# First keys placed in three parts ahead of the small loads, scales made a batch further ahead, search slots that signal from their last operations

## The diff under test

Three things change. SyncE places the keys of batches 2 and 3, 4 and 5, and 6 and 7 in three calls of 16 issues each and issues all small loads behind them; GpSimd prepares the last two batches of keys both in its first step. In the attentions attn0, attn1 and attn3, GpSimd makes the scale of batch b+3 ahead of the split of batch b+2, where before it made that of b+2 in the same step. In the search, the four MATCH_REPLACE8 of the last round each signal `topk` by themselves, where before VectorE waited for the last and then issued a bare signal; the wait for `psel` moves ahead of the second MAX8; and the weights of the very last slot are made by VectorE, with the same three operations that GpSimd had.

```diff
             sp.wait_ge(k0_zero, 2)
             place_first(2, HB, k0_pair)
+            sp.wait_ge(k0_late, 2)
+            sp.wait_ge(k0_zero, 3)
+            sp.wait_ge(k0_wiped, 2)
+            place_first(HB, HB + 2, k0_half)
+            sp.wait_ge(k0_late, HB)
+            place_first(HB + 2, B, k0_rest)
             for part in range(NPART):
...
-            sp.wait_ge(k0_late, HB)
-            sp.wait_ge(k0_zero, 3)
-            sp.wait_ge(k0_wiped, 2)
-            place_first(HB, B, k0_half)
...
                 def step(b, p, has):
-                    if has(2):
-                        scale_of(ph, b + 2, p)
...
                     if has(1):
                         bring_values(ph, b + 1, 1 - p)
-                    if layer is None and b < 2:
-                        split_late(HB + 2 + b)
+                    if layer is None and b == 0:
+                        split_late(HB + 2)
+                        split_late(HB + 3)
+                    if has(3):
+                        scale_of(ph, b + 3, 1 - p)
                     if has(2):
                         split(ph, b + 2, p)
...
                 bring_values(ph, 0, 0)
+                if layer is not None:
+                    scale_of(ph, 2, 0)
                 split(ph, 1, 1)
...
+                    scale_of(ph, 2, 0)
                 straight(step, LAG, LAG)
...
+                    if ph == "attn0" and b == HB + 2:
+                        pe.wait_ge(k0_rest, 16 * PLACES)
...
+                                if rnd == 0 and j == 1:
+
+                                    hold(dve, s["psel"], of(at, "psel", b, g + 1 - 2))
                                 found[j] = own.mark(dve.max(v8[:, r, j, rnd, :], src[:, r, j, :]))
                         between(g, rnd, 0)
                         if b is not None:
-                            if rnd == 0:
-
-                                hold(dve, s["psel"], of(at, "psel", b, g + 1 - 2))
                             for j in range(GH):
                                 if j % 2 == 0:
                                     need_alone(found[j + 1])
-                                taken[j] = own.mark(dve.match_replace(sel[:, r, j, :], v8[:, r, j, rnd, :], src[:, r, j, :],
-                                                                      TAKEN))
+                                ins = dve.match_replace(sel[:, r, j, :], v8[:, r, j, rnd, :], src[:, r, j, :], TAKEN)
+                                if rnd < ROUNDS - 1:
+                                    taken[j] = own.mark(ins)
+                                else:
+                                    ins.then_inc(s["topk"], 1)
                         between(g, rnd, 1)
-                    if b is not None:
-                        need(taken[-1])
-                        dve.sem_inc(s["topk"], 1)
...
                         search(b if has(0) else None, g, between)
+                        if (b, g) == (B - 1, NG - 1):
+                            last_weights(b, g)
```

More of the change, by code:

```diff
@@ L58 @@
 ATTN0 = {k: n for k, n in ATTN.items() if k not in ("onT_ps", "onT", "o_ps")}
-TOPK = {**{k: n for k, n in ATTN.items() if k not in ("sx", "p")}, "qb": 2, "q_up": 2, "qst": 2, "ss": NG, "topk": NG, "sd": NG, "sk": NG, "ex": NG, "psel": NG}
+TOPK = {**{k: n for k, n in ATTN.items() if k not in ("sx", "p")}, "qb": 2, "q_up": 2, "qst": 2, "ss": NG, "topk": NG * GH, "sd": NG, "sk": NG, "ex": NG, "psel": NG}
 BIT = dict(h0=1, var=1, rstd=1, xn=1, xnT_ps=1, xnT=1, gu_ps=1, gate=1, h=1, hqT_ps=1, hqT=1, dn_ps=1, x=1)
@@ L316, in build @@
         k0_late_upper, k0_late = sem("k0_late_upper"), sem("k0_late")
-        k0_pair, k0_half = sem("k0_pair"), sem("k0_half")
+        k0_pair, k0_half, k0_rest = sem("k0_pair"), sem("k0_half"), sem("k0_rest")
         k0_masked = sem("k0_masked")
@@ L360, in build @@
         dve_own, act_own, pool_own = sem("dve_own"), sem("act_own"), sem("pool_own")
-        held = sem("held")
         stored = sem("stored")
@@ L385, in hold @@
             eng.wait_ge(what, value)
-            if not isinstance(value, int):
-                eng.sem_inc(held, 1)
         def straight(step, lead, lag, first=0):
@@ L644, in shift @@
                 def shift(b, g):
-                    pool.wait_ge(s["topk"], of(at, "topk", b, g + 1))
+                    pool.wait_ge(s["topk"], of(at, "topk", b, GH * (g + 1)))
                     if not (isinstance(b, int) and b == 0):
@@ L664, in step @@
                         b1, g1, k1 = slot(b, g, 1)
-                        if has(k1):
+                        k1_pool = has(k1) and (b1, g1) != (B - 1, NG - 1)
+                        if k1_pool:
                             shift(b1, g1)
@@ L1720, in bitffn @@
                 act.wait_ge(k0_half, 16 * PLACES)
+                act.wait_ge(k0_rest, 16 * PLACES)
                 straight(step, 2, 2)
@@ L2189, in search, with last_weights @@
                                     need_alone(found[j + 1])
-                                taken[j] = own.mark(dve.match_replace(sel[:, r, j, :], v8[:, r, j, rnd, :], src[:, r, j, :],
-                                                                      TAKEN))
-                        between(g, rnd, 1)
-                    if b is not None:
-                        need(taken[-1])
-                        dve.sem_inc(s["topk"], 1)
+                                ins = dve.match_replace(sel[:, r, j, :], v8[:, r, j, rnd, :], src[:, r, j, :], TAKEN)
[3 more added lines that the diff above has]
+                                    ins.then_inc(s["topk"], 1)
+                        between(g, rnd, 1)
+                def last_weights(b, g):
+                    dve.wait_ge(s["psel"], of(at, "psel", b, g))
+                    dve.wait_ge(s["topk"], of(at, "topk", b, GH * (g + 1)))
+                    dve.wait_ge(s["pt_ps"], of(at, "pt_ps", b, g + 1 - 4))
+                    dve.tensor_tensor(p_sb[:, g, :, :], ss[:, g % 2, :, :],
+                                      v8[:, g % 2, :, 0, 0:1].to_broadcast([P, GH, P]), ALU.subtract).then_inc(s["sd"], 1)
+                    dve.tensor_scalar(sel[:, g % 2, :, :], sel[:, g % 2, :, :], TAKEN, None, ALU.is_equal)\
+                       .then_inc(s["sk"], 1)
+                    dve.wait_ge(s["ex"], of(at, "ex", b, g + 1))
+                    dve.wait_ge(s["sk"], of(at, "sk", b, g + 1))
+                    dve.tensor_tensor(p_sb[:, g, :, :], p_sb[:, g, :, :], sel[:, g % 2, :, :], ALU.mult)\
+                       .then_inc(s["psel"], 1)
                 def step(b, p, has):
```

## What the kernel has to compute

```python
x = x + L0_xattn(layernorm(x), ctx)              # heads cut from x and ctx, no projections
x = x + L0_ffn(layernorm(x))                     # ternary weights, quantized activations
x = x + L1_xattn(layernorm(x), ctx)              # projected q, k, v and output
x = x + L1_ffn(layernorm(x))                     # 8 experts, top 2, capacity
x = x + L2_xattn(layernorm(x), ctx)              # softmax over the 32 best keys only:
#   topk_scores, idx = lax.top_k(scores, 32); w = softmax(topk_scores); out = w @ V[idx]
x = x + L2_ffn(layernorm(x))                     # experts choose tokens
x = x + L3_xattn(layernorm(x), ctx)              # projected, with a temperature
x = x + L3_ffn(layernorm(x))                     # 8 experts, top 2

def _layernorm(x, axis=-1, eps=1e-05):
    m = jnp.mean(x, axis=axis, keepdims=True)
    v = jnp.var(x, axis=axis, keepdims=True)
    return (x - m) / jnp.sqrt(v + eps)
```

## Baseline

| what | value |
|---|---|
| median of 3 runs | 788.73 us (787.98 to 792.06) |
| the profiled execution, and its span | 788.94 us, 787.1 us |
| DVE busy (VectorE) | 584.7 us (74%) |
| PE busy (TensorE) | 606.1 us (77%) |
| ACT busy (ScalarE) | 508.7 us (65%) |
| POOL busy (GpSimd) | 293.6 us (37%) |
| chain that ended last, by engine | DVE 45%, PE 33%, ACT 7%, POOL 5%, SPq 5% |
| L2190 MATCH_REPLACE8, 512 of them | 135.6 us busy, 278 ns each |
| L2181 MAX8, 512 of them | 110.8 us busy, 279 ns each |

### Profiler output for the unedited kernel

How to read it: one execution, slowest core, us unless ns; L and a number is a source line. 1 busy time by engine, 2 the same in 40 slices (tenths; PEclk the granted TensorE clock), 3 DMA queues, 4 the chain that set the end, 5 groups by cost and what they waited for, 6 DMA issues and landing times.

```text
span 787.1 us, 16026 instructions
## 1 busy us (share of the span) xinstructions
PE 606.1 (77%) x5148; PEld 495.6 (63%) x5148; DVE 584.7 (74%) x2609; ACT 508.7 (65%) x1101; POOL 293.6 (37%) x372
## 2 busy tenths in 40 slices
PE   6676878699889678777777643533987898999998
PEld 6454533466689566666666522322885666999998
DVE  7885889678735999999999999678547786333332
ACT  6574745578646787888878732210856887787785
POOL 5742210343124667777677674420004340000000
PEclk9897989799989998999999955565998999999999
DMA  4234504643200000000000110000060000000000
GB/s 135 27 34 78 185 27 92 171 93 50 54 2 1 2 1 1 2 2 2 1 1 2 49 52 9 0 0 1 2 214 1 2 1 2 5 5 8 4 5 8
DMA packets 36513, 26.19 MB, mean 33 GB/s; under 512 B 11158, under 2 KB 29646, under 8 KB 36431
## 3 DMA queue, kind: packets, MB, share of 16 engines
q1 hardware_dynamic: 36431, 25.18, 13.3%
HBM read 19.92 MB, written 3.67 MB: 30 GB/s over the span
## 4 chain that ended last, share of the span: by engine, by line
DVE 45%; PE 33%; ACT 7%; POOL 5%; SPq 5%; issue 4%; DMA 0%; DVEq 0%; POOLq 0%; ACTq 0%
DVE sb_shared L2190 17%; DVE sb_v L2181 13%; PE bank L1259 7%; PE bank L1267 7%; SPq L444 3%; SPq L437 2%; POOL sb_q_st L610 2%; DVE sb_p_sb L2053 2%; PE bank L946 2%; PE bank L1076 2%; POOL sb_q_st L607 2%; ACT sb_qb L1500 2%; ACT sb_p_sb L1541 2%; DVE sb_shared L2341 1%; DVE sb_ec_top L2338 1%
## 5 line engine op out<-in xcount | busy, mean ns | idle before, releaser
L2190 DVE MATCH_REPLACE8 sb_shared<-sb_v,sb_shared 128x128 f32<-128x128 f32 x512 | 135.6, 278 | 0.0
L2181 DVE MAX8 sb_v<-sb_shared 128x8 f32<-128x128 f32 x512 | 110.8, 279 | 2.9 <-ACT sb_shared L1632 0.2
L584 POOL TENSOR_TENSOR sb_rstd<-sb_ve,sb_minus_half 128x1 f32<-128x1 f32 x48 | 26.7, 557 | 213.5 <-DVE sb_ve L1878 207.9
L1105 PE MATMUL bank<-sb_w,sb_hT 128*128 128x128 f32 x512 | 71.9, 285 | 31.9 <-ACT sb_id_rep L1641 31.9
L1105 PEld LDWEIGHTS bank<-sb_w,sb_hT 128*128 128x128 f32 x512 | 65.2, 198 | 36.1 <-ACT sb_hT L1610 35.6
L1736 ACT ACTIVATE sb_k_part<-bank,sb_b_col 128x128 f32<-128x128 f32 x256 | 70.8, 390 | 26.6 <-PE bank L1259 26.3
L2045 DVE TENSOR_REDUCE sb_mx<-bank 128x4 f32<-128x512 f32 x96 | 65.5, 682 | 14.1 <-PE bank L855 13.9
L2286 DVE SCALAR_TENSOR_TENSOR sb_x_res<-bank,sb_gates,sb_x_res 128x128 f32<-128x128 f32 x64 | 22.4, 351 | 72.0 <-PE bank L1267 72.0
L1076 PE MATMUL bank<-sb_ctx_tok,sb_w 128*128 128x128 f32 x512 | 71.8, 286 | 1.7 <-DVE sb_x_res L2090 1.7
L1547 ACT COPY sb_pt_sb<-bank 128x512 f32<-128x512 f32 x96 | 56.9, 592 | 21.8 <-PE bank L946 19.8
L2053 DVE TENSOR_TENSOR sb_p_sb<-bank,sb_mx 128x512 f32<-128x512 f32 x96 | 65.9, 687 | 5.0
(11 more groups left out here) (326 smaller groups left out, 1411.3 us busy)
## 6 DMA issues: line engine op xcount, KB each, us to landing
sb_w<-in_L_ffn_w SPq DMA_DIRECT2D x16, 256.0 KB, 5.2
sb_k_st<-key_parts SPq DMA_DIRECT2D x64, 64.0 KB
sb_w<-in_L_ffn_W SPq DMA_DIRECT2D x16, 256.0 KB, 4.3
key_parts<-sb_k_part SPq DMA_DIRECT2D x6, 512.0 KB, 8.5
sb_k_part<-key_parts SPq DMA_DIRECT2D x4, 512.0 KB, 7.5
sb_k_st<-sb_k_part SPq DMA_DIRECT2D x16, 64.0 KB
sb_w<-in_L_ffn_W_down SPq DMA_DIRECT2D x2, 456.0 KB
sb_w<-in_L_ffn_W_up SPq DMA_DIRECT2D x1, 682.0 KB
```

The source lines that it names most:

```text
L1105: ins = pe.matmul(Y_BANK[1][:, 0:D], hT[:, e % 2, c, :], w2[:, e, c, :], start=(c == 0), stop=(c == NC - 1))
L2181: found[j] = own.mark(dve.max(v8[:, r, j, rnd, :], src[:, r, j, :]))
L2190: taken[j] = own.mark(dve.match_replace(sel[:, r, j, :], v8[:, r, j, rnd, :], src[:, r, j, :], TAKEN))
```

## Timing with the edit

The edit saved 2.4% of the run time.

The kernel after the change takes 770.47 us, the median of 4 runs (769.20 to 770.85), against 789.07 us for the kernel before in its 4 runs (787.98 to 792.06). The ratio is 0.9761, with a 95% interval of 0.9731 to 0.9792, so 18.6 us are gone. The profiled execution took 770.65 us, with a span of 768.9 us.

What follows compares the result with a forecast made beforehand. VectorE was taken to set the pace of every stage the change touches. 788.7 less 24.5 us (7.5, 11, 5 and 1) is 764; with 3 us kept back the forecast was 767 us, range 760 to 777.

Steps and rivals of the forecast that it cites:

- The keys: First attention: VectorE's 7.96 us wait for batch 4 goes once its keys are placed before the small loads, -7.5 us.
- near 85: First attention: small loads end near 85 us, still ahead of their first reader, which VectorE reaches at about 90.
- The scales: VectorE's 16 waits for GpSimd's scale, 16.9 us: made one batch earlier it is in time; two thirds counted, -11 us.
- a price: GpSimd's split starts some 0.5 us later, behind the newer scale, with over 1.5 us of slack before the scores want it.
- ScalarE's load as the second limit: ScalarE has nearly as much work in a batch as VectorE, so only two thirds of the scale waits count.
- The search: Search slot ends: without the wait and bare signal, 0.2 us in each of 32 slots, less where VectorE waits anyway, -5 us.
- The last weights: Search, last slot: its weights made on VectorE instead of GpSimd, -1 us.
- 3 held back: Whole kernel: 3 us kept back from the summed gain for waits that come up where the removed ones go.
- The strongest case for the other side: GpSimd's variance wait delays scores 1 to 1.5 us in some 20 batches, late small loads hold the second stage: 795 us.

## Review

### Why the prediction was right as a whole, and wrong in two terms

The forecast was 767 us (760 to 777), faster; the kernel takes 770.47 us, 18.6 us less than before. The main cause is waits of VectorE that vanished in three places, and somewhat under half of the gain comes from the keys (their wait of 7.96 us). Between the two profiled executions the first attention lost 7.8 us, the second 2.0, the search stage 4.9 and the last attention 3.5, together the whole difference of 18.2 us in the span.

**The keys: right.** The forecast was that VectorE's 7.96 us wait for the scores of batch 4 goes, for 7.5 us, because SyncE now issues all placings of keys before the small loads. It did go. With this part alone in the kernel before, the first attention took 70.8 us instead of 79.6 and the kernel 776.69 us, ratio 0.9817 (0.9767 to 0.9867). That ratio is more than the stage explains; the execution was also quicker in stages that the edit does not touch, at a higher granted clock in some of them. Within the stage the clock is no separate cause: the kernel before has 1.00 in the two batches ahead of the wait and 0.70 in the batch that holds it. The small loads end at 85.84 us, as forecast ("near 85"), and are not waited for by the reader at 93.43 us. The margin is thinner than it looks: with the keys alone the stage is shorter still, and the reader waited 1.8 us for them.

**The scales: the step that failed.** The forecast took 16.9 us of waits for GpSimd's scale and had two thirds of them, 11 us, come back. The waits did vanish, down to 1.5 us, but the part alone gave 785.99 us against 791.06, ratio 0.9922 (0.9892 to 0.9952), so about 5 us, less than half. Two things stood behind the wait, and neither was in the sum.

- The operation that no longer waits now runs beside GpSimd's 1.28 us split operation and is held up by it: 1.17 us in place of 0.35, ending 0.08 us after GpSimd does. Its line went from 16.4 to 30.8 us busy in the kernel for the same 48 operations. 11.3 of these 14.4 us came in the attentions, against the 15.4 us of waits that went; the rest came in the search stage. In 17 of 18 cases in the attentions it ended 0.08 or 0.09 us after GpSimd's operation, whether it had started 0.14 or 0.79 us into it. The Trainium skill (SBUF — State Buffer, section "Who interferes with whom") states such an exclusive hold of a shared pair of ports for this kind of operation; this trace agrees with it, and with the accumulator form, which the page exempts, a run showed 0.34 us at the same place (with the subtraction alone, without the multiplication).
- Right behind it stands a ring. TensorE turns the normalized input late in its program order, ScalarE waits 0.90 us for that turn, and TensorE then waits 0.28 us for a copy that ScalarE makes later. With the lengthened operation removed the batch still took 7.13 us instead of 7.21. With TensorE's turn moved earlier alone it took 7.30. With both it took 6.63, and the kernel 762.43 us, ratio 0.9651 (0.9614 to 0.9688), though without the multiplication by the scale. Halving TensorE's query products changed neither batch, so it is the order and not the amount of work.

The forecast named a price (the split starts later, with slack) and ScalarE's load as the second limit. In the attentions with projections the price was as small as it said: TensorE's waits for a split are one of 1.1 us in the second attention, before and after. In the first attention the scales gained nothing as a whole: 83.1 against 81.4 us without the change of the keys, and 72.2 against 70.8 with it. Without it, the wait for the keys took the gain: the batches ahead of that wait were 0.9 us shorter in sum, and the wait was 12.36 us instead of 8.96, behind a placing that began 2.0 us later. With it, the loss lies in three early batches: 12.88 us against 12.16 with the keys alone, at a granted clock of 0.72 in both; then 9.26 and 8.24 us at 0.84 and 0.79, against 7.88 and 7.52 at 1.00. The next two batches, at 1.00 in both kernels, took 7.04 and 7.05 us against 7.19 and 7.53, so there the scales did gain. GpSimd's new wait for a variance (up to 4.50 us) did not hold up TensorE: none of TensorE's waits in this stage is put down to a split. Why the clock was lower in two of these batches, and what the 0.7 us of the first one are, stays open.

**The search: right in the sum, partly by luck.** The forecast was that the wait and the bare signal at a slot's end cost 0.2 us in each of 32 slots, 5 us in all. The next operation now starts 0.07 us before the last one ends instead of 0.15 after it, and with this part alone the stage took 248.9 us where the old code took 253.5 to 254.5: 4.6 to 5.6 us. The kernel took 786.38 us, ratio 0.9946 (0.9915 to 0.9977). In the kernel with the whole change an ordinary slot is 0.23 to 0.24 us shorter, a little more than forecast. But in four slots VectorE's normalization, which had begun near the end of a GpSimd operation of 1.27 us, now begins 0.26 us into it and takes about 1.09 us instead of 0.33. Those slots are about 0.5 us longer than before; by the slots of two other batches, where it is not lengthened (8.13 and 8.22 us against 8.89), this took back some 2.7 us by estimate. It was not in the sum, and no run here removes it.

**The last weights: not seen.** They were to give 1 us on VectorE. The three operations do take 1.80 us there (0.69, 0.42 and 0.69) against 3.80 on GpSimd (1.05, 1.49 and 1.26), but the stage took 249.6 us with them on VectorE and 248.9 without. VectorE has work of its own behind them that they push back: GpSimd's scales for the next stage, which need it, begin 4.6 us after the last operation of the search, where they began 4.0 us after it.

**The sum.** 24.5 us were counted, and 3 held back for waits that come up elsewhere. The scales' term was some 6 us too large; the reserve of 3 covered half of that. It was meant for waits elsewhere, while the loss lay in the very operation whose wait was removed and in the ring behind it. So the total fits better than the terms it was added up from. The three parts, each alone, come to 14.4, 5.1 and 4.7 us by their medians, more than the 18.6 of the whole; the first of these numbers holds 5.6 us from outside its stage. The strongest case for the other side, 795 us by a late split and late small loads, did not come: the second attention got shorter by 2.0 us.

### What to carry to other kernels

Before you count a wait as a gain, ask what runs on the neighbouring engine at the time to which its operation moves: here 15.4 us of waits turned into 11.3 us of the same operation beside GpSimd. A change of timing can do the same where no wait was removed: the search's new slot ends, with the earlier wait in them, lengthened four normalizations of the search stage from 0.33 to 1.09 us. Where a batch has two limits of nearly the same length, taking either away shows nothing, so look for a second wait in the trace of the kernel that disappointed (here ScalarE's 0.90 and TensorE's 0.28 us) and take both away in one experiment. Issue what is needed first in a queue first, and then look up when the reader of what was put back arrives.

### What the runs showed of the hardware that was not expected

- A VectorE normalization of 128x128 took 0.34 us alone and 1.17 us when it started beside a GpSimd operation of 1.28 us; it ended 0.08 us after GpSimd's operation. Across 17 cases with starts from 0.14 to 0.79 us into GpSimd's operation, it took between 1.22 and 0.58 us, and ended 0.08 or 0.09 us after it each time. The form with an accumulator and one operation took 0.34 us, and 0.08 more for reading the accumulator, beside the same GpSimd operation.
- VectorE's subtraction that reads the scores from a bank took 0.68 to 0.69 us, whether GpSimd was in the midst of its split or not.
- The granted clock of the same stage differs between executions, and so does its time. The first attention showed 0.86 to 0.95; the ternary part behind it took 44.5 us at 0.92, and also at 0.88, and 46.7 us at 0.84 with unchanged code. The kernel before ranged from 786.93 to 797.05 us in 19 runs on one chip. Effects of a few microseconds are therefore to be read from the stage they belong to.
